# Four edits to a four-layer kernel: split biases, context loaded in two halves, fewer gathers up front, a transposed product

### What is the reference?

```python
x = x + tanh(g_xattn[0]) * rope_attention(layernorm(x), ctx, ctx)   # 16 heads of 16, rope in two dimensions
x = x + tanh(g_ffn[0]) * experts(layernorm(x))                      # 7 experts of 704, one for each row, and a shared one
x = x + tanh(g_xattn[1]) * resampler(ctx, layernorm(x))             # 16 heads of 64, keys of ctx and x
x = x + tanh(g_ffn[1]) * linear_fp8(layernorm(x))                   # the one below

def linear_fp8(t):                       # weight 256x256, bias 256
    xq, xs = quant_fp8(t)                # one scale for all of t, from its greatest absolute value
    wq, ws = quant_fp8(weight)
    return ((xq @ wq.T) * (xs * ws) + bias).astype(bfloat16)
```

### What does the change do?

- First stage: the product of two biases (k, v) stays at the start; that of the other two (q, output) moves behind the first k and v projection. VectorE makes the biased k and v and the normed x of batch 0 ahead of the rope tables. GpSimd no longer computes the scale of the second part of x and the gated output bias before the rope of the first k, but after it. The statistics of the second part of x and the normed x of batch 1 move behind the rope of the first q, and batch 1's turn on TensorE moves to the next step.
- ctx: a buffer of the first two stages is shared and also takes the first eight batches of ctx, loaded late in the experts' stage with the layer norm's scales. The other eight are loaded in the resampler's stage once the second gather has landed.
- Gathers: one, where there were three and a fourth in the first step, is issued ahead of the first scale of the latents; the others follow it, at most two batches ahead.
- Last stage: the product is made transposed (the weight is the stationary operand). ScalarE makes the scaled rows, and brings the product out with scale and bias (a bias for each partition). Even pairs are turned back on TensorE, and VectorE adds the gated result to the residual; odd pairs keep the identity products, now with the product as the stationary operand. The clip from above at 448 is gone from the rounding's first step.

```diff
--- before.py
+++ after.py
...
-                pool.wait_ge(s_b4, 2)
+                pool.wait_ge(s_b4, 1)
                 pool.tensor_scalar(bias[:, 1, :], bias[:, 1, :], -DH0 ** -0.5, None, ALU.mult).then_inc(s_bias, 1)
                 stats_gpsimd(pool, 0)
-                pool.wait_ge(C["s_tanh"], 1)
-
-                pool.tensor_scalar(bias[:, 3, :], bias[:, 3, :], tg[:, 0:1], None, ALU.mult).then_inc(s_bias, 1)
-                pool.wait_ge(s_bias, 2)
-                stats_gpsimd(pool, 1)
                 pool.wait_ge(s_tabs, 1)
...
+                    if b == 0:
+                        stats_gpsimd(pool, 1)
+                        pool.wait_ge(s_b4, 2)
+                        pool.wait_ge(C["s_tanh"], 1)
+                        pool.tensor_scalar(bias[:, 3, :], bias[:, 3, :], tg[:, 0:1], None, ALU.mult).then_inc(s_bias, 1)
+                        pool.wait_ge(s_bias, 2)
...
-                act.wait_ge(s_bp, 2)
-                for i in range(2):
-                    act.activation(bias[:, 2 * i:2 * i + 2], pS[i][:].rearrange("p h t -> p (h t)").rearrange(
-                        "p (w n) -> p w n", w=2), ACT.Copy).then_inc(s_b4, 1)
...
+                act.wait_ge(s_bp, 1)
+                act.activation(bias[:, 1:3], flat(pS[0][:]).rearrange("p (w n) -> p w n", w=2),
+                               ACT.Copy).then_inc(s_b4, 1)
                 act.wait_ge(s_tab, ANGLE_STEPS)
                 act.activation(sc[:, 0], red[:, 0], ACT.Sin).then_inc(s_sin, 1)
                 act.activation(sc[:, 1], red[:, 2], ACT.Sin).then_inc(s_sin, 1)
+                act.wait_ge(s_bp, 2)
+                act.activation(bias[:, 0:4:3], flat(pS[1][:]).rearrange("p (w n) -> p w n", w=2),
+                               ACT.Copy).then_inc(s_b4, 1)
 
...
                 pe.wait_ge(s_brow, 16)
-                for i in range(2):
-                    pe.matmul(pS[i][:].rearrange("p h t -> p (h t)"), one_row[:], brow[:, 2 * i * D:2 * (i + 1) * D],
-                              start=True, stop=True).then_inc(s_bp, 1)
-                pe.wait_ge(C["s_ident"], 1)
...
                 project_kv(0)
+                for i, part in enumerate((0, 3)):
+                    mm = pe.matmul(flat(pS[1][:])[:, i * D:(i + 1) * D], one_row[:], brow[:, part * D:(part + 1) * D],
+                                   start=True, stop=True)
+                mm.then_inc(s_bp, 1)
+                pe.wait_ge(C["s_ident"], 1)
                 for n, b, a, z, w, e in steps():
                     if a is not None:
                         scores(a, 0)
+                    if a == 0:
+                        turn_x(1, None)
...
-                    if n is not None or w is not None:
+                    if n != 1 and (n is not None or w is not None):
                         turn_x(n, w)
...
-                dve.wait_ge(s_sin, 2)
-
-
-                dve.wait_ge(C["s_masks"], 2)
-                for s in range(2):
-                    ins = dve.tensor_scalar(cosT[:, :, :, s, :], sc[:, 1], rest[:], None, ALU.mult)
-                    link(ins)
-                    ins = dve.tensor_scalar(sinT[:, :, :, s, :], sc[:, 0], rest[:], -1.0 if s == 0 else 1.0,
-                                            ALU.mult, ALU.mult)
-                    link(ins)
-
-                dve.tensor_copy(low[:, 0:1], first[:]).then_inc(s_tabs, 1)
-
                 def norm(b):
...
+                dve.wait_ge(s_bias, 1)
+                bias_kv(0)
+                dve.wait_ge(s_rstd, 1)
+                norm(0)
+                dve.wait_ge(s_sin, 2)
+
+
+                dve.wait_ge(C["s_masks"], 2)
+                for s in range(2):
+                    ins = dve.tensor_scalar(cosT[:, :, :, s, :], sc[:, 1], rest[:], None, ALU.mult)
+                    link(ins)
+                    ins = dve.tensor_scalar(sinT[:, :, :, s, :], sc[:, 0], rest[:], -1.0 if s == 0 else 1.0,
+                                            ALU.mult, ALU.mult)
+                    link(ins)
+
+                dve.tensor_copy(low[:, 0:1], first[:]).then_inc(s_tabs, 1)
+
                 for n, b, a, z, w, e in steps():
-                    if n is not None:
+                    if n is not None and n >= 2:
                         dve.wait_ge(s_rstd, part_of(n) + 1)
                         norm(n)
-                    if n == 0:
-                        dve.wait_ge(s_bias, 1)
-                        bias_kv(0)
-                        statistics(1)
-                    if n == 1:
-                        dve.wait_ge(s_bias, 2)
                     if a is not None:
                         minima(a)
                     if w is not None:
...
                     if b is not None:
                         if b >= 1:
                             bias_kv(b)
+                        if b == 0:
+                            dve.wait_ge(s_b4, 2)
                         bias_q(b)
                     if z is not None:
                         norm_o(z)
                     if b is not None:
                         rope_q(b)
+                        if b == 0:
+                            statistics(1)
                         if b + 2 < len(XPARTS):
                             statistics(b + 2)
+                        if b == 0:
+                            dve.wait_ge(s_rstd, 2)
+                            norm(1)
...
+                    if t == NT - 3:
+                        sp.wait_ge(s_chi, 8)
+                        sp.wait_ge(s_clo, 8)
+                        sp.dma_start(early_ctx(C["stage"]), T["ctx"][:, 0:CEARLY]).then_inc(C["s_cx0"], 16)
+                        sp.dma_start(C["gb"][:], T["C_gb"]).then_inc(C["s_gb"], 16)
...
+CEARLY = 8
+
+
+def early_ctx(stage):
+
+    return stage[:].rearrange("p u n -> p (u n)")[:, 0:CEARLY * D].rearrange("p (b n) -> p b n", n=D)
...
-                sp.dma_start(cx[:, 0:1], T["ctx"][:, 0:1]).then_inc(s_cx[0], 16)
-                sp.dma_start(gb[:], T["C_gb"]).then_inc(s_gb, 16)
-                sp.dma_start(cx[:, 1:NB], T["ctx"][:, 1:NB]).then_inc(s_cx[1], 16)
+                sp.wait_ge(s_yg[1], 16)
+                sp.dma_start(cx1[:], T["ctx"][:, CEARLY:NB]).then_inc(s_cx1, 16)
...
-                for j in range(3):
-                    gather(j)
+                gather(0)
                 for c, n, b, a, z, w in steps():
                     if n is not None:
                         scale_latents(n)
-                    if c is not None and c + 3 < NB:
-                        gather(c + 3)
+                    if n == 0:
+                        gather(1)
+                    if n is not None and n + 2 < NB:
+                        gather(n + 2)
                     if a is not None:
...
-                    if b <= 1:
-                        dve.wait_ge(s_cx[b], 16)
-                    dve.tensor_scalar(xc[:, 0], cx[:, b], mvctx[:, b, 0:1], rctx[:, b:b + 1], ALU.subtract,
+                    if b == 0:
+                        dve.wait_ge(C["s_cx0"], 16)
+                    if b == CEARLY:
+                        dve.wait_ge(s_cx1, 16)
+                    src = cx0[:, b] if b < CEARLY else cx1[:, b - CEARLY]
+                    dve.tensor_scalar(xc[:, 0], src, mvctx[:, b, 0:1], rctx[:, b:b + 1], ALU.subtract,
...
-        yb = sb("yb", [P, 2, W], BF16)
-        fin = sb("fin", [P, 2, W])
+        yT = sb("yT", [P, 2, KT, 2 * P], BF16)
+        fin = sb("fin", [P, 4, W])
         pM = ps("pM", [P, P])
         pT = [ps(f"pT{i}", [P, 2 * KT, P], BF16) for i in range(2)]
-        pY = [ps(f"pY{i}", [P, W]) for i in range(2)]
-        pF = [ps(f"pF{i}", [P, W]) for i in range(2)]
+        pY = [ps(f"pY{i}", [P, KT, 2 * P]) for i in range(2)]
+        pB = [ps(f"pB{i}", [P, W], BF16) for i in range(2)]
+        pF = ps("pF", [P, W])
 
         s_in = sem("bias_in")
...
             @block.scalar
             def _(act):
-                def finish(p):
-                    act.wait_ge(s_fp, p + 1)
-                    if p >= 2:
-                        act.wait_ge(s_out[p % 2], 16 * (p // 2))
-                    act.activation(fin[:, p % 2], pF[p % 2][:], ACT.Copy).then_inc(s_fin, 1)
-
-                for p in range(NP):
+                def scaled(r):
+
+                    wait(act, s_xq, r - 1)
+                    act.activation(place[:, r % 2, 0, 0:GROUPS[r] * W], group(r), ACT.Copy,
+                                   scale=sc[:, 0:1]).then_inc(s_z, 1)
+
+                def turned(p):
                     act.wait_ge(s_Tp, p + 1)
                     wait(act, s_y, p - 1)
                     act.activation(xT[:, p % 2], pT[p % 2][:], ACT.Copy).then_inc(s_T, 1)
-                    if p >= 1:
-                        finish(p - 1)
-                finish(NP - 1)
+
+                def rounded_y(p):
+
+                    act.wait_ge(s_y, p + 1)
+                    wait(act, s_bp, p // 2)
+                    wait(act, s_fp, (p - 1) // 2)
+                    for m in range(KT):
```

(164 more changed lines are left out.)

### Where does the old version spend its time?

The page is one execution under the profiler, slowest core; times in us unless marked ns, Lnnn a source line. Parts: engine busy times, 40 slices in busy tenths (PEclk is TensorE's granted clock), DMA queues, the critical chain, the costliest instruction groups (busy, mean ns, idle before and its releaser), DMA issues. The chain is left out here.

```text
span 1031.3 us, 24396 instructions
## 1 busy us (share of the span) xinstructions
PE 931.7 (90%) x8895; PEld 674.0 (65%) x8895; DVE 643.2 (62%) x1298; ACT 650.7 (63%) x1831; POOL 452.8 (44%) x521
## 2 busy tenths in 40 slices
PE   6899999999987869999937999999999999999856
PEld 3677777775543447777715677777777777777632
DVE  6566666635766634444323777777777777776665
ACT  3689899962444524444303877787788778877612
POOL 5467776636470000000014655555665555555510
PEclk8799999987998979999967999999999999999989
DMA  8201100001365422221130000000000000000002
GB/s 315 72 12 34 33 13 11 7 2 55 115 209 171 135 79 71 75 83 63 32 112 11 7 6 8 7 7 7 6 8 7 6 3 2 2 2 3 1 6 82
DMA packets 22964, 48.39 MB, mean 47 GB/s; under 512 B 3521, under 2 KB 14401, under 8 KB 22594
## 3 DMA queue, kind: packets, MB, share of 16 engines
q1 hardware_dynamic: 20162, 38.45, 11.4%
q0 software_dynamic: 2688, 8.39, 2.4%
HBM read 36.87 MB, written 9.96 MB: 45 GB/s over the span
## 5 line engine op out<-in xcount | busy, mean ns | idle before, releaser
L1770 POOL TENSOR_TENSOR CE<-CE,Crs 128x1024 f32<-128x1024 f32 x64 | 123.4, 1928 | 121.9 <-DVE Crs L2031 121.9
L1844 PE MATMUL CpP<-Ckv,wide 128*128 128x256 bf16 (+1 forms) x1536 | 142.1, 249 | 3.4 <-POOL Ckv L1760 3.4
L1844 PEld LDWEIGHTS CpP<-Ckv,wide 128*128 128x128 bf16 x1536 | 119.8, 99 | 21.0 <-POOL Ckv L1760 4.0
L1676 ACT ACTIVATE CE<-CpS,Clow 128x256 f32<-128x256 f32 x256 | 118.2, 487 | 0.8 <-DVE Clow L2027 0.8
L2036 DVE TENSOR_TENSOR CPT<-CpP,CPT 128x512 bf16<-128x512 f32 x128 | 85.4, 678 | 32.3 <-ACT CPT L1683 32.1
L1844 PE MATMUL CpP<-wide,Ckv 128*128 128x512 bf16 x384 | 93.4, 380 | 0.5 <-DVE Cv L2023 0.5
L1764 POOL TENSOR_TENSOR CkT<-Cwhole,CkT 128x512 bf16<-128x512 f32 x64 | 74.6, 1166 | 43.5 <-ACT CkT L1664 43.5
L1683 ACT ACTIVATE CPT<-CpP 128x512 bf16<-128x512 f32 x128 | 75.3, 602 | 25.3 <-PE CpP L1889 22.2
L444 ACT ACTIVATE AE<-ApS,Alow 128x128 f32<-128x128 f32 x256 | 90.0, 389 | 0.0
L1423 PE MATMUL Bbank<-Bwe,Bxh 128*128 x528 | 84.2, 317 | 1.0 <-DVE Bxh L1471 1.0
L2027 DVE TENSOR_REDUCE Clow<-CpS 128x4 f32<-128x1024 f32 x64 | 77.6, 1212 | 0.0
(11 more groups left out here) (264 smaller groups left out, 2055.9 us busy)
## 6 DMA issues: line engine op xcount, KB each, us to landing
Bstage<-in_B_we SPq DMA_DIRECT2D x28, 544.0 KB, 3.6
Bstage<-in_C_w POOLq DMA_DIRECT2D x8, 512.0 KB, 4.2
slots<-zero SPq DMA_DIRECT2D x22, 128.0 KB, 3.3
Bxs<-slots SPq DMA_DIRECT2D x22, 128.0 KB, 2.2
results<-Bysb SPq DMA_DIRECT2D x22, 128.0 KB, 1.7
Awst<-in_B_ws SPq DMA_DIRECT2D x4, 544.0 KB, 3.5
AcT<-in_ctxT SPq DMA_DIRECT2D x16, 128.0 KB, 2.1
Acx<-in_ctx SPq DMA_DIRECT2D x1, 2048.0 KB, 14.2
```

The lines of the kernel that those rows point to most:

```text
L1676: ins = act.activation(E[:, g, s], pS[g % 2][:, s], ACT.Exp, bias=low[:, g, s:s + 1], scale=-1.0, accum_out=sums[:, g, s:s + 1])
L1770: pool.tensor_tensor(E[:, g], E[:, g], rs[:, g].unsqueeze(2).broadcast_to([P, 4, NK]), ALU.mult).then_inc(s_En, 1)
L1844: mm = pe.matmul(out, lhs(a, k), rhs(c, k), start=(i == 0), stop=(i == 3 * KT - 1))
```

### What were the times without the change?

| what | before |
|---|---|
| median of 3 runs | 1031.41 us (1025.36 to 1033.3) |
| profiled execution, its own time | 1032.99 us |
| profiled execution, span | 1031.3 us |
| busy: PE / DVE / ACT / POOL | 931.7 / 643.2 / 650.7 / 452.8 us |
| PE busy in 20.00:30.00, 30.00:40.00 | 7.86, 8.64 us of 10 |
| granted clock in 20.00:30.00, 30.00:40.00 | 0.95, 0.57 |
| PE busy in 560.00:800.00 | 238.14 us of 240 |
| DMA share in 530.00:537.50, 537.50:543.70 | 0.92, 0.03 |
| PE busy in 530.00:537.50, 537.50:543.70 | 0.00, 0.02 us |
| DVE busy in 1004.20:1011.30 | 5.72 us of 7.10 |
| granted clock in 998.50:1004.20, 1004.20:1011.30 | 0.51, 1.00 |
| DMA of ctx, most of it, issue to landing | 14.2 us (median of the page) |

### What was expected?

TensorE's waits at three places bound the gain, each ahead of a stretch it fills: resampler 7.5 us, last stage 5, first stage 2. Together 14.5 us off 1031.41 gives 1017 us, range 1008 to 1024.

### What happened to the run time?

Faster: a run takes 1.1% less time than it did.

| what | before | changed |
|---|---|---|
| median | 1032.04 us of 4 runs (1025.36 to 1033.3) | 1018.73 us of 4 runs (1017.18 to 1020.85) |
| ratio, 95% interval | | 0.9885 (0.9837 to 0.9934) |
| profiled execution, its own time / span | 1032.99 / 1031.3 us | 1020.24 / 1018.5 us |
| first gather issues | 529.62 | 525.93 |
| from there to the resampler's first product on TensorE | 18.50 us | 14.07 us |

The lower half of the table cuts both profiled spans at the same four events. The differences, 3.69, 4.43, 0.48 and 4.20 us, add up to the 12.80 us between the spans.

A forecast was written before the change was run, and what follows sets the result against it.

The forecast's parts named there:

- its largest term: Resampler's start: ctx in early saves 5 us, one gather ahead some 3 us of 3.6; together 7.5 us.
- the gather's landing sets the start: Resampler: with ctx in early, the gather is used 2.8 us after issue, as on a quiet DMA, saving 5 us.
- its own two terms, 5 and 3: Resampler: 5 us from early ctx, some 3 us from one gather ahead; the prediction put them together at 7.5 us.
- Its price for ctx: Resampler: loading ctx early saves 5 us, as the first gather no longer queues behind 2 MB of ctx.
- VectorE as the pace before: Last stage, old kernel: VectorE takes 7.1 us for two pairs, working 5.72 and waiting 1.31 for the product.
- ScalarE with its waits for the product: Last stage, changed: ScalarE works 4.4 us plus waits, pace 5.5 to 6 us; over 3.5 groups saves say 5 us.
- ScalarE's exit of the product: Last stage: ScalarE's bringing the product out was put at about 1.5 us within its 4.4 us for two pairs.
- VectorE's rest: Last stage: VectorE, without 0.75 us of scaled rows and one of two 0.75 us evictions, keeps 4.4 us.
- the 2 us: First stage: without batch 1's norm ahead of q, and k's rope following the tables, first scores come 2 us earlier.
- the way to a slower kernel: First or last stage: granted clock at 0.5 for 15 to 20 us longer gives 1034 us; over 1% slower: 0.03.
- the 17 us that it allowed: The clock case: a lower granted clock eats the gains and gives 1034 us where 1017 us was predicted.

### Why the total came close while its largest term was wrong

The kernel became faster by 13.3 us (1032.04 to 1018.73, ratio 0.9885, 0.9837 to 0.9934); 14.5 us were forecast. The main cause that the profiles show is two stages that became shorter. The resampler's first product follows its first gather (the indirect DMA that fetches a batch's rows) after 14.07 us in place of 18.50, because a pause of 7 to 8 us on GpSimd, ahead of its first vector instruction there (the first scale), starts after one gather instead of four and has no load of ctx beside it. The last stage takes 33.83 us in place of 38.03. These are 8.6 of the 12.8 us between the two profiled spans.

**Resampler: the step that failed was "the gather's landing sets the start, so an early ctx gives 5 us, and fewer gathers give 3 us of a wait on GpSimd".** The landing did come 4.95 us earlier, and the wait of the ready input did not shrink but grew, from 3.60 to 4.12 us; the stage's start came 4.43 us earlier where 7.5 us were forecast (its own two terms, 5 and 3, make 8). The prediction read the 7.73 us of idle time on GpSimd, "issue" in the profile, as a wait that the number of gathers makes. It is a pause ahead of the first vector instruction that follows partition_all_reduce, as a run showed in which one tiny GpSimd instruction was put behind partition_all_reduce in the experts' stage: the pause, 7.47 us, then stood ahead of the tiny instruction, the scale followed its input at once, the first product came 10.21 us after the gather, and the kernel took 1015.29 us. The compiled program asks at this place for a library of GpSimd functions, and the profile has the request as MODIFY_POOL_CONFIG, 0.06 us long, at the start of the pause; it moved with the pause. That code is loaded in the pause is inferred from this and not seen: in the changed kernel no DMA packet shows in its last 5.5 us. The Trainium skill, GPSIMD Engine Reference, section 2.1 Instruction dispatch, says that the first call to a freshly loaded kernel pays a load of approximately 6 us without a visible instruction. The trace agrees in kind, with 7.08 us in place of 6. (The 14.2 us shown for a load of ctx before belong to the first stage; the resampler's load of 1920 KB landed 8.4 us after its issue.)

**The two edits give their gain only together.** With ctx early alone the first product came 0.96 us later than before; with one gather ahead alone, 0.94 us earlier; with both, 4.43 us earlier. Profiles with the same code in this stage differed by up to 0.4 us. Fewer gathers let the pause start 3.77 us earlier (1.09 us instead of 4.86 us after the first issue), but then it runs into the ctx traffic and lasts 10.56 us; the early ctx takes that traffic away. The prediction had added two prices that belong to one chain. Its price for ctx holds where the pause is moved away: 14.94 us with ctx late, 10.21 us with ctx early.

**Last stage: the way was foreseen; one cost was too small, and the groups did not gain alike.** The prediction had VectorE as the pace before, relieved by the scaled rows and one of two evictions, and after it ScalarE with its waits for the product, at 5.5 to 6 us for two pairs over 3.5 like groups. In the chain that ended last, TensorE's products and ScalarE's steps do alternate, with VectorE absent. But the groups took 5.73, 6.71 (granted clock 0.63) and 5.48 us (1.00), where they had taken 5.74, 7.10 and 6.83 us. The first gave nothing, and 3.1 of the stage's 4.2 us came with the third and the stretch behind it (10.75 us for 12.52); 5 us were forecast. ScalarE's exit of the product was the mis-sized term, 1.02 us for a pair, so 2.04 us for two in place of 1.5. VectorE's rest was a slip, as 5.72 less twice 0.75 is 4.22 and not 4.4 us; it worked 4.5 us. By itself the edit shortened the stage to 34.34 us, but the kernel's time did not show it (ratio 0.9993, 0.9958 to 1.0028).

**First stage: the 2 us were not confirmed.** They were to come as an earlier start of the first scores (the products of q and k). In the profiled run of the changed kernel these came 2.28 us earlier and the second k and v projection 1.2 us; with the edits of the first stage alone the scores came 0.13 us earlier and the projection 0.5 us later, and the kernel's ratio was 0.9992 (0.9961 to 1.0023), which neither shows 2 us nor excludes them. The order of work did change as foreseen (the first rope of k at 12.78 in place of 14.94). What the prediction left out is TensorE's own work ahead of the scores: the same four products took 1.10 us in the one run and 2.05 us in the other. Why is not shown; the granted clock reads 1.00 over both.

**What made up the sum.** The two shown gains are 4 us less than forecast for them (8.6 for 12.5). Ahead of the first gather, where 2 us were forecast for the first stage, came 3.69 us. They cannot be put down to an edit: with the first two stages' code unchanged the first gather issued at 529.62 in one profiled run and at 522.24 in another. Over eight profiles it issued at 519.89 to 525.93 in the three with the changed first stage, and at 529.51 to 530.67 in four of the five with the old one; whether the edits make the early issue more frequent stays open, as ten timed runs with them alone showed no clear gain. So the forecast of 1017 us met 1018.73 with errors that cancelled, which is luck. How much of the 13.3 us is that spread stays open too: the interval of the ratio is 7 to 17 us, and beside later runs the kernel before had medians of 1029.54 and 1027.95 us (13 runs each), 2.5 and 4.1 us below its 1032.04 here. The clock, which the prediction named as the way to a slower kernel, goes with that spread: from 35 to 45 us the granted clock was 0.50 in the four profiles that issued at 529.51 to 530.67, 0.68 in the one at 525.93 (the changed kernel), and 0.96 to 1.00 in the three at 519.89 to 523.85. But the 7.4 us between those two runs are less than half of the 17 us that it allowed.

### What carries over to other kernels?

A wait that ends with "issue" and no releaser is a question to the order of instructions before it is a price: look for an instruction that the timeline leaves out, and ask what is queued ahead of it. Two waits that end at the same instruction are not to be added; each is worth only what sticks out over the other, so the order in which they are removed decides what a run shows (here about 1 us later and 1 us earlier for either alone, 4.43 us earlier for both). Where a special GpSimd instruction precedes ordinary ones, a tiny ordinary one in an idle stretch behind it can move the pause off the path: here the first product came 3.86 us earlier for one line.

### What did the runs show of the hardware?

- The pause on GpSimd ahead of the first vector instruction behind partition_all_reduce began with a MODIFY_POOL_CONFIG in every profile. It lasted 6.92 to 7.47 us where 0.13 to 0.37 MB of DMA fell into it, 7.73 to 8.68 us with 1.18 to 1.29 MB, and 10.56 us with 2.10 MB.
- The same code of the first two stages took up to 7.4 us less in one profiled run than in another (first gather at 522.24 and 529.62); the granted clock from 35 to 45 us was 1.00 in the one and 0.50 in the other, and over all eight profiles a higher clock there went with an earlier gather. This is as large as the gain of either stage, so for gains of 4 us the profile's stage lengths (33.79 to 34.34 against 37.97 to 39.38 us) said more than ten timed runs.
